# Column numbers and batch weights read from a PSUM bank in a three-layer graph attention kernel

### What does this kernel compute?

```python
def gat_layer(x, src, dst, W, b, a, Wr):          # H = 2 heads, F = 64, three layers
    xl = (x @ W + b).reshape(-1, H, F)
    s = leaky_relu(xl[dst] + xl[src], 0.2)
    logits = einsum('ehf,hf->eh', s, a)
    m = segment_max(logits, dst)
    ex = exp(logits - m[dst])
    alpha = ex / segment_sum(ex, dst)[dst]
    out = segment_sum(xl[src] * alpha[:, :, None], dst)
    return elu(out + (x @ Wr)[:, None, :]).mean(axis=1)

x = layernorm(x + three_gat_layers(x))
m = sum over r of where(etypes == r, 1, 0)[:, None] * (x[src] @ Wrel[r])
x = layernorm(x + segment_sum(m, dst))
```

### What was edited?

At the start VectorE copies the column numbers from SBUF into the first 128 columns of PSUM bank 7, and both layers' one-hot comparisons read them there. Once in a batch VectorE copies the 32 weights of a lane from SBUF into the same bank, and the messages are the gathered rows (SBUF) times these weights (PSUM) instead of times a column of the tile of messages. Bank 7 is thereby used by VectorE alone; the fall and the turned exponents move to bank 6 beside the turned one-hots, with new waits of TensorE on ScalarE's reads of that bank, and ScalarE takes its exponential of the fall ahead of its other work in a step. In the relational layer the four sums of a step share a bank (banks 0 to 3 in turn), VectorE waits once for all four, and TensorE waits once a step.

```diff
         ps_hot = banks[6][:, :].bitcast(BF16)[:, 0:GROUP * P]
         ps_rows = [banks[2 + i][0:1, P:P + 2 * HEADS * BATCH] for i in range(2)]
         ps_cols = [banks[2 + i][0:HEADS * BATCH, 2 * P:2 * P + 2] for i in range(2)]
-        ps_fall = banks[7][:, 0:HEADS]
-        ps_w = banks[7][:, P:P + HEADS * BATCH]
+        ps_fall = banks[6][:, 2 * P:2 * P + HEADS]
+        ps_w = banks[6][:, 3 * P:3 * P + HEADS * BATCH]
+        col = t["col_ps"]
+        w_dve = banks[7][:, P:P + HEADS * BATCH]
         ps_hT = [banks[i][:, 0:P] for i in range(2)]
         ps_y = [banks[2 + i][:, 0:2 * (HF + D)].rearrange("p (a f) -> p a f", a=2) for i in range(2)]
 
...
         ahead_done, local_done, rows_ready, carry_set = sem("ahead_done"), sem("local_done"), sem("rows_ready"), sem("carry_set")
         carried_done, sides_done, kept, fall_step, fall_done = sem("carried_done"), sem("sides_done"), sem("kept"), sem("fall_step"), sem("fall_done")
         cols_ready, cols_taken, peak_step, below_done = sem("cols_ready"), sem("cols_taken"), sem("peak_step"), sem("below_done")
-        exp_done = sem("exp_done")
+        exp_done, weight_kept = sem("exp_done"), sem("weight_kept")
         w_ready, shrink_ready, shrunk = sem("w_ready"), sem("shrink_ready"), sem("shrunk")
         p_ready, msg_ready, s_ready, acc_done = sem("p_ready"), sem("msg_ready"), sem("s_ready"), sem("acc_done")
         fin, elu_in, elu_exp, node_done = sem("fin"), sem("elu_in"), sem("elu_exp"), sem("node_done")
...
                                                     start=(slot == 0), stop=(slot == BATCH - 1), **ONE)
                         last.then_inc(logits_ready, 1)
                     if stage(n, i, -1):
+                        if i % PER == REST_AT % PER and later(n, i, REST_AT):
+                            pe.wait_ge(shrink_ready, l * BATCHES + batch_of(n, i - REST_AT) + 1)
+                        if i % PER == MESSAGE % PER and later(n, i, MESSAGE):
+                            pe.wait_ge(exp_done, l * BATCHES + batch_of(n, i - MESSAGE) + 1)
                         turn_hot(n, i + 1, l)
                     if stage(n, i, MESSAGE):
 
...
                         for side in range(2):
                             nc.tensor.transpose(ps_cols[(i - CHAIN_AT) // PER % 2][:, side:side + 1], sides[:, side, :, :].rearrange("p h s -> p (h s)"), k["ident"][0:1, 0:1])
                         pe.wait_ge(fall_done, b + 1)
+                        if stage(n, i, -1):
+                            pe.wait_ge(hotT_ready, g + 2)
                         if later(n, i, CHAIN_AT + PER):
-                            pe.wait_ge(w_ready, b)
                             pe.wait_ge(exp_done, b)
                         nc.tensor.matmul(ps_fall, hot[0:1, first, :], fall[:, :], start=True, stop=True, **ONE).then_inc(cols_ready, 1)
                     if i % PER == REST_AT % PER and stage(n, i, REST_AT):
...
                         b = l * BATCHES + batch_of(n, i - REST_AT)
                         pe.wait_ge(below_done, b + 1)
                         pe.wait_ge(shrink_ready, b + 1)
+                        if stage(n, i, -1):
+                            pe.wait_ge(hotT_ready, g + 2)
                         pe.sem_inc(k["begun"], 1)
                         rows = HEADS * BATCH
                         nc.tensor.transpose(ps_w, below[:, :], k["ident"][0:rows, 0:rows]).then_inc(w_ready, 1)
...
 
                 def step(n, i, l):
                     g = l * STEPS + n * RING + i
+                    if i % PER == REST_AT % PER and stage(n, i, REST_AT):
+
+                        b = l * BATCHES + batch_of(n, i - REST_AT)
+                        act.wait_ge(cols_ready, b + 1)
+                        if later(n, i, REST_AT + PER):
+                            act.wait_ge(shrunk, b)
+                        nc.scalar.activation(shrink[:, :], ps_fall, ACT.Exp).then_inc(shrink_ready, 1)
                     if stage(n, i, MESSAGE):
 
                         j = (i - MESSAGE) % RING
...
                             act.wait_ge(w_ready, b + 1)
                             if later(n, i, MESSAGE + 2 * PER):
                                 act.wait_ge(p_ready, g - MESSAGE - PER)
+                                act.wait_ge(weight_kept, b - 1)
                             nc.scalar.activation(weight[:, j // PER % 2, :], ps_w, ACT.Exp).then_inc(exp_done, 1)
                         act.wait_ge(exp_done, b + 1)
                         if later(n, i, MESSAGE + 2):
...
                         if later(n, i, 2):
                             act.wait_ge(logits_ready, g - 1)
                         nc.scalar.activation(zl[:, i % 2, :], ps_z[i % 2], ACT.Copy, scale=0.2).then_inc(z02_ready, 1)
-                    if i % PER == REST_AT % PER and stage(n, i, REST_AT):
-
-                        b = l * BATCHES + batch_of(n, i - REST_AT)
-                        act.wait_ge(cols_ready, b + 1)
-                        if later(n, i, REST_AT + PER):
-                            act.wait_ge(shrunk, b)
-                        nc.scalar.activation(shrink[:, :], ps_fall, ACT.Exp).then_inc(shrink_ready, 1)
                     if stage(n, i, -1):
                         turned_hot(n, i + 1, l)
 
...
             nc.vector.memset(wcat[:, :, :], 0.0).then_inc(node_done, 1)
             nc.vector.memset(slide[:, :], 0.0).then_inc(cleared, 1)
             nc.vector.memset(carry_in[:, :], -BIG).then_inc(cleared, 1)
-            dve.wait_ge(cleared, 2)
+            nc.vector.tensor_copy(col, k["col"][:, :]).then_inc(cleared, 1)
+            dve.wait_ge(cleared, 3)
             dve.wait_ge(zero_rows, 16)
             with dve.Fori(0, LAYERS) as l:
                 dve.wait_ge(weights_loaded, l * 96 + 96)
...
 
                 nc.vector.memset(acc[:, :], 0.0).then_inc(cleared, 1)
                 nc.vector.memset(carry_in[0:1, 0:LINE:S1], -BIG).then_inc(cleared, 1)
-                dve.wait_ge(cleared, l * 2 + 4)
+                dve.wait_ge(cleared, l * 2 + 5)
 
                 def one_hots(n, i, l):
 
...
                         dve.wait_ge(s_ready, l * STEPS + n * RING + (i - (RING - 1)))
                     j = i % RING
                     place = e["place"][:, bass.ds(n * (RING * GROUP) + i * GROUP, GROUP)].unsqueeze(2).to_broadcast([P, GROUP, P])
-                    nc.vector.tensor_tensor(hot[:, j * GROUP:j * GROUP + GROUP, :], k["col"][:, :].unsqueeze(1).to_broadcast([P, GROUP, P]), place,
+                    nc.vector.tensor_tensor(hot[:, j * GROUP:j * GROUP + GROUP, :], col.unsqueeze(1).to_broadcast([P, GROUP, P]), place,
                                             ALU.is_equal).then_inc(hot_ready, 1)
 
                 def step(n, i, l):
...
                     def message():
 
                         j = (i - MESSAGE) % RING
+                        b = l * BATCHES + batch_of(n, i - MESSAGE)
+                        if j % PER == 0:
+                            dve.wait_ge(exp_done, b + 1)
+                            nc.vector.tensor_copy(w_dve, weight[:, j // PER % 2, :]).then_inc(weight_kept, 1)
+                        dve.wait_ge(weight_kept, b + 1)
+                        p = w_dve.rearrange("p (h s) -> p s h", h=HEADS)[:, j % PER * GROUP:j % PER * GROUP + GROUP, :]
                         dve.wait_ge(p_ready, g - (MESSAGE - 1))
                         nc.vector.tensor_tensor(msg[:, j % 2, :, :, 0:D], xs[:, j * GROUP:j * GROUP + GROUP, :].rearrange("p s (h f) -> p s h f", h=HEADS),
-                                                msg[:, j % 2, :, :, D:D + 1].to_broadcast([P, GROUP, HEADS, D]), ALU.mult).then_inc(msg_ready, 1)
+                                                p.unsqueeze(3).to_broadcast([P, GROUP, HEADS, D]), ALU.mult).then_inc(msg_ready, 1)
 
                     def scan_ahead():
 
...
         hot = sb("hot_r", [P, RING, GROUP, P])
         prod = sb("prod", [P, 2, 2, RELS * D])
         ps_hT = [banks[i][:, 0:P] for i in range(2)]
-        ps_s = [banks[i][:, 0:D] for i in range(8)]
+        ps_s = [banks[i][:, 0:GROUP * D].rearrange("p (s f) -> p s f", s=GROUP) for i in range(4)]
 
         weights_loaded, zeroed, zero_row, acc_clear = sem("rel_weights"), sem("rel_zeroed"), sem("rel_zero_row"), sem("acc_clear")
         hs_ready, hT_ps, hT_ready = t["hs_ready"], t["hT_ps"], t["hT_ready"]
...
                 pe.wait_ge(gathered[i], n * 64 + (GATHERED + 64))
                 for s in range(GROUP):
                     slot = i * GROUP + s
-                    if not (first and slot < 8):
-                        pe.wait_ge(acc_done, n * (RING * GROUP) + (slot - 7))
-                    nc.tensor.matmul(ps_s[slot % 8], hot[:, i, s, :], rows[:, slot, :], start=True, stop=True).then_inc(s_ready, 1)
+                    if s == 0 and not (first and i < 4):
+                        pe.wait_ge(acc_done, n * (RING * GROUP) + (slot - 3 * GROUP))
```

(9 more changed lines are left out.)

### What does the profiler show before the change?

How to read it: one execution, slowest core, us unless ns; L and a number is a source line. 1 busy time by engine, 2 the same in 40 slices (tenths; PEclk the granted TensorE clock), 3 DMA queues, 4 the chain that set the end, 5 groups by cost and what they waited for, 6 DMA issues and landing times. The chain is left out here.

```text
span 9861.0 us, 194492 instructions
## 1 busy us (share of the span) xinstructions
PE 6504.0 (66%) x46812; PEld 5442.8 (55%) x46812; DVE 5473.0 (56%) x15448; ACT 1992.0 (20%) x5161; POOL 6723.0 (68%) x6694
## 2 busy tenths in 40 slices
PE   4777777777677777777757777777774333333332
PEld 2666666666266666666626666666662333333332
DVE  2566666666356666666636666666666333333333
ACT  1222222222222222222222222222223000000000
POOL 1677777777077777777707777777760777777775
PEclk5899999999599999999959999999997555555555
DMA  2333333334133333333313333334435111111111
GB/s 80 101 102 104 102 103 102 102 103 101 28 106 102 103 103 103 103 102 103 91 38 102 104 103 103 103 102 104 104 81 199 49 26 26 26 26 26 26 26 32
DMA packets 1121371, 825.77 MB, mean 84 GB/s; under 512 B 302403, under 2 KB 1001077, under 8 KB 1120822
## 3 DMA queue, kind: packets, MB, share of 16 engines
q0 software_dynamic: 213920, 383.94, 16.9%
q1 hardware_dynamic: 891138, 432.10, 15.3%
q10 hardware_dynamic: 15764, 4.80, 0.2%
HBM read 740.04 MB, written 79.97 MB: 83 GB/s over the span
## 5 line engine op out<-in xcount | busy, mean ns | idle before, releaser
L802 POOL DMA_INDIRECT ring<-table,idx x4992 | 5064.1, 1014 | 2153.7 <-issue 1506.9
L1421 POOL DMA_INDIRECT rows<-rel_table,idx_r x1664 | 1631.1, 980 | 650.1 <-issue 506.4
L1086 DVE TENSOR_TENSOR acc<-acc,bank 128x130 f32 x4992 | 1412.6, 283 | 678.9 <-issue 296.1
L867 PE MATMUL bank<-ident,ring 128*128 128x128 f32 x4992 | 811.5, 287 | 1481.0 <-DMA ring<-table,idx 1240.0
L1090 DVE TENSOR_TENSOR zl<-bank,zl 128x512 f32<-128x512 f32 x1248 | 861.1, 690 | 1520.6 <-ACT zl L1007 1510.9
L1507 PE MATMUL bank<-rows,hot_r 128*128 128x64 f32 x3328 | 816.6, 427 | 1334.0 <-DMA rows<-rel_table,idx_r 1287.0
L1507 PEld LDWEIGHTS bank<-rows,hot_r 128*128 128x128 f32 x3328 | 740.9, 328 | 1410.4 <-issue 1410.4
L1007 ACT ACTIVATE zl<-bank 128x512 f32<-128x512 f32 x1248 | 745.3, 597 | 3730.9 <-PE bank L870 3714.5
L896 PE MATMUL bank<-msg,ring 128*128 128x130 f32 x9984 | 1438.7, 287 | 53.1 <-DVE acc L1086 51.6
L867 PEld LDWEIGHTS bank<-ident,ring 128*128 128x128 f32 x4992 | 540.0, 143 | 1596.3 <-issue 1546.6
L883 PE MATMUL bank<-zl,slide 128*32 128x128 f32 x9984 | 1404.3, 287 | 0.0
(11 more groups left out here) (189 smaller groups left out, 3861.9 us busy)
## 6 DMA issues: line engine op xcount, KB each, us to landing
xlw<-table SPq DMA_DIRECT2D x4992, 64.0 KB
ring<-table,idx POOLq DMA_INDIRECT x4992
rel_table<-prod SPq DMA_DIRECT2D x98, 512.0 KB, 3.3
rows<-rel_table,idx_r POOLq DMA_INDIRECT x1664
table<-xl SPq DMA_DIRECT2D x147, 128.0 KB, 1.8
mask_in<-masks SPq DMA_DIRECT2D x624, 24.1 KB
idx<-srcs SPq DMA_DIRECT2D x312, 8.0 KB
link_in<-chains SPq DMA_DIRECT2D x312, 0.5 KB
```

The source lines that it names most:

```text
L802: nc.gpsimd.indirect_dma_start(xs[:, i * GROUP + s, :], None, table, bass.IndirectOffsetOnAxis(ap=idx[:, i * GROUP + s:i * GROUP + s + 1], ...
L867: nc.tensor.matmul(z[:, s * P:s * P + P], xs[:, i * GROUP + s, :], k["ident"][:, :], start=(s == 0), stop=False, is_transpose=True, **ONE)
L1086: nc.vector.tensor_tensor(a, a, ps_s[s // 2][:, s % 2, :, :].rearrange("p h f -> p (h f)"), ALU.add).then_inc(acc_done, 1)
L1421: nc.gpsimd.indirect_dma_start(rows[:, slot, :], None, rel_table, bass.IndirectOffsetOnAxis(ap=idx[:, slot:slot + 1], axis=0)).then_inc(ga ...
```

### How fast was the old version?

| what | value |
|---|---|
| median of 3 runs (lowest to highest) | 9860.1 us (9859.53 to 9871.42) |
| time of the profiled execution | 9862.83 us |
| its span in the profile | 9861.0 us |
| POOL (GpSimd) busy | 6723.0 us, 68% |
| PE (TensorE) busy | 6504.0 us, 66% |
| DVE (VectorE) busy | 5473.0 us, 56% |
| ACT (ScalarE) busy | 1992.0 us, 20% |
| mean busy share of the 16 DMA engines, 2740 to 4850 us | 0.39 |
| granted TensorE clock, 2740 to 4850 us | 0.97 of full speed |

### What happened to the run time?

New time over old: 0.961, so faster.

The changed kernel takes 9483.15 us (median of 4 runs, 9481.73 to 9486.29) against 9865.76 us before (4 runs, 9859.53 to 9880.8): a ratio of 0.961, 95% interval 0.9594 to 0.9627. That is 383 us less. The profiled execution took 9481.96 us, its span is 9480.1 us.

A forecast was written before the change was run, and what follows sets the result against it. GpSimd's indirect DMAs were taken to bound the kernel; at most 423 us (360 attention, 63 relational), less a fifth, gave 290 + 55 = 345 us and 9515 us, range 9425 to 9620 us.

The forecast's parts named there:

- What bounds the kernel: GpSimd's indirect DMAs, 0.30 us of issuing between them, keep TensorE waiting for gathered rows; four make a step of 5.26 us.
- What makes the DMAs long: VectorE reading two SBUF operands holds GpSimd back: a DMA took 1.30 us beside messages, 0.94 us undisturbed.
- a fifth: Share of the 423 us gain left to smaller two-SBUF operations, giving 290 us attention and 55 us relational.
- the smaller operations: VectorE's scan backwards, two peaks and shrinking of the sum, which stay on two SBUF operands; their place against DMAs shifts.
- the floor: Indirect DMA at 0.942 us, down from means of 1.014 us (attention layers) and 0.980 us (relational layer).
- the new copy: VectorE's copy of 32 columns, once in four steps, was to fall into idle time.
- the way to a slower kernel: Bank 6 waits put TensorE and ScalarE in series: 4.6 us a batch, kernel near 10,020 us; slower had chance 0.06.

The follow-up runs named there:

- run 475: Not a run label: 475 counts DMAs in the run adding a comparison on two SBUF operands to the changed kernel, 9594.02 us.

### Why was the prediction right, and where its sizes were off?

**The main cause.** The kernel is paced by GpSimd, which issues four indirect DMAs a step. A VectorE operation with both inputs in SBUF made those DMAs longer, and the change took the two longest such operations (the messages and the one-hot comparisons) out of that form. With only these two operands moved back to SBUF, and all other parts of the change kept, the kernel took 9857 us, a ratio to the kernel before of 0.9998 (0.9988 to 1.0008): all of the 383 us, to within that interval, hang on where two operands lie.

**What bounds the kernel.** The prediction said that GpSimd's indirect DMAs follow one another at 0.30 us and TensorE waits for their rows. Right, and still so after the change: the indirect DMAs got shorter by 383.1 us in all and the span by 380.9 us.

**What makes the DMAs long.** The prediction said that VectorE, when it reads two SBUF operands, holds GpSimd back. It read this from only two DMAs of the kernel before: 1.30 us beside an operation on two SBUF operands, 0.94 us beside one on PSUM and SBUF. Right, and shown by a pair of runs that differ in nothing but where an additional VectorE operation reads its first operand: 9594 us from SBUF and 9471 us from PSUM, at the same 0.55 us of VectorE time a step. The traces also give the size. A DMA that starts while such an operation is running is held from about 0.12 us after its start to the end of the operation. With the messages alone reading SBUF twice, one ended 4010.21 + 0.67 - 4010.28 = 0.60 us after the start of a DMA that took 1.42 - 0.94 = 0.48 us too long. With the one-hots alone doing so, one ended 0.56 us after the start and the DMA was 0.44 us too long. With the additional operation it was 0.41 us and 0.29 us. In that run 475 DMAs started 0.1 to 0.4 us after an addition had begun; for eight in ten of them the remaining time of the addition less the excess over 0.942 us was between 0.122 and 0.129 us. A one-hot that began 0.42 us after the start of a DMA cost it nothing.

**The sum.** The prediction saw at most 423 us (360 us attention, 63 us relational), left a fifth to the smaller operations that still read SBUF twice, and came to 345 us and 9515 us. By its own fifth it should have been 338 us: four fifths of 63 us are 51 us, not the 55 us it added. Measured were 383 us and 9483 us. The term that was mis-sized is that fifth: the mean DMA fell to 949 and 946 ns where 942 was the floor, so (949 - 942) / (1014 - 942) = 10% of the gain was left in the attention layers and (946 - 942) / (980 - 942) = 11% in the relational layer. Even that is not all due to the smaller operations, since the median DMA, too, takes 947 ns in both layers of the changed kernel (945 ns before). The smaller operations meet a DMA's start seldom, and only briefly: from 3900 to 4200 us 8 of 240 DMAs took over 0.96 us in the changed kernel, 53 of 229 before. And where one does, the message that follows it no longer prolongs the hold (the last section shows such a pair).

**Messages and one-hots.** The prediction named the two together. With only the messages' weights back in SBUF the kernel took 9717 us, 234 us more than the changed kernel, all in the attention layers. With only the one-hots' column numbers back it took 9610 us, 127 us more, of which 71 us in the relational layer and 55 us in the attention layers. The trace of the kernel before already had this split: in the attention layers, putting each DMA down to the operation that VectorE ran 0.12 us after its start gives 254 of 362 us of excess over 0.942 us to the messages and 59 us to the one-hots.

**What the change adds.** The prediction had the new copy and the new waits fall into idle time. The copy of the weights takes 195 ns, 312 times, 61 us in all on an engine that is busy for 58% of the span, and no slowing by it shows. The new waits around bank 6, which were to be the way to a slower kernel, did not bind: TensorE still has about 0.9 us of idle time before a step, ended by a gathered row. At the slower pace of the kernel before, the new waits and the regrouped banks cost or bring nothing beyond 0.12%: the kernel that has all of them and both operands in SBUF takes the same time. At the faster pace the DMAs got shorter by 383.1 us and the span by 380.9 us, which leaves no more than a few us for a cost of them.

By the Trainium skill, page "SBUF — State Buffer", section "Who interferes with whom", the second SBUF input of a VectorE instruction comes through a read interface that is shared with GpSimd; no run here looks into the interfaces themselves. The same section reports a probe in which `tensor_tensor` operations did not stall DMAs, and infers as the reason that the making of descriptors needs the write interface. For the indirect DMAs of this kernel, which take their row numbers from a tile in SBUF, the measurement shows a stall: 973 ns on average beside the additional operation on two SBUF operands, 948 ns beside the same one with an operand in PSUM. Which of an indirect DMA's accesses is held is not shown; a plain DMA issued by GpSimd was not tried.

### What carries over to other kernels?

Where GpSimd sets the pace with indirect DMAs, look in the timeline for the ones that are longer than their minimum, and for the VectorE operation that ran across their start: if it has two SBUF inputs, move the operand that is reused (a constant, a batch's weights) to PSUM. It cost VectorE nothing here: a message took 667 ns after and 669 ns before. Add up the excess over the undisturbed duration for all such DMAs; it is the ceiling of the gain, here 423 us, of which 383 us came. Put each long DMA down to the operation that ran across its start, to learn which operand is worth moving. An engine that is far from busy can still hold the one that sets the pace, through the kind of its operands and not through its load.

### What did the runs show of the hardware that was not expected?

The hold depends on the order of starting. A one-hot on two SBUF operands that was running when a DMA began lengthened it by its remaining time less about 0.12 us (1.38 us in all, where it ended 0.56 us after the start); one that began 0.42 us into a DMA left it at 0.95 us and itself took its usual 0.68 us. With only the one-hots reading SBUF twice, 295 one-hots of the attention layers began within 0.5 us after the start of a DMA, and none of these DMAs took over 0.96 us.

Operations on two SBUF operands that follow one another without a break hold a DMA together. The first of these timelines is of the kernel before, the second of the changed kernel. In both a DMA starts while VectorE finds a peak from two SBUF operands, and a message follows:

```profile
3008.31 0.33 DVE L1166 SCALAR_TENSOR_TENSOR peak<-mask_in,side_cols,local 32x128 f32<-32x128 f32 x1
3008.56 1.51 POOL L802 DMA_INDIRECT ring<-table,idx  x1 [0.30 <-issue]
3008.57 0.67 DVE L1096 TENSOR_TENSOR msg<-ring,msg 128x512 f32<-128x512 f32 x1
```

```profile
3970.02 0.33 DVE L1183 SCALAR_TENSOR_TENSOR peak<-mask_in,side_cols,local 32x128 f32<-32x128 f32 x1
3970.13 1.05 POOL L804 DMA_INDIRECT ring<-table,idx  x1 [0.30 <-issue]
3970.29 0.67 DVE L1113 TENSOR_TENSOR msg<-ring,bank 128x512 f32<-128x512 f32 x1
```

Before, the message ended 0.68 us after the start of the DMA, which was 1.51 - 0.94 = 0.57 us too long. With the weights in PSUM the excess is 1.05 - 0.94 = 0.11 us, and the peak had ended 0.22 us after the start: the hold ends with the peak.

Giving VectorE 0.55 us more work a step (1,248 x 0.547 = 683 us in all) from an operand in PSUM and one in SBUF left the time at 9471 us. The changed kernel's 9483 us are from another occasion, and the kernel before took 9904 us on the chip of the first and 9859 to 9866 us otherwise, so nothing finer is read from that difference.
